# The last but one output chunk whole and ahead of the last values

## The diff under test

The last values chunk and the last but one output chunk change places in the stream. The last but one output chunk is loaded by one transfer of 1 MB, multiplied as a whole into `vo_ps` and copied by ScalarE alone, like the six before it. The product of the last values moves behind it and out of the loop, with its copy, its transpose and the copy of that in one row; then come the four additions of unit 6, and only the last unit's output chunk is loaded, multiplied and copied by quarters, its first three products ahead of its first addition. The general path shares this code and changes with it.

```diff
--- before.py
+++ after.py
@@ -43,6 +43,7 @@
     order = [("k", 0)]
     for n in range(chunks + 2):
         order += [(kind, m) for kind, m in (("k", n + 1), ("q", n), ("v", n - 1), ("o", n - 2)) if 0 <= m < chunks]
+    order[-3], order[-2] = order[-2], order[-3]
     return order
 
 
@@ -146,7 +147,7 @@
         ctx_in, bias_in, ffn_w_in = sem("ctx_in"), sem("bias_in"), sem("ffn_w_in")
         full_ctx_in, full_bias_in = sem("full_ctx_in"), sem("full_bias_in")
         weights_in = [sem(f"weights_in{i}") for i in range(RING)]
-        last_in = [[sem(f"last_in{w}_{c}") for c in range(DC)] for w in range(2)]
+        last_in = [sem(f"last_in{c}") for c in range(DC)]
         out_stored = sem("out_stored")
 
 
@@ -236,14 +237,14 @@
                 if n >= RING:
 
                     sp.wait_ge(chunk_used, n - RING + 1)
-                if n < len(ORDER) - 2:
+                if n < len(ORDER) - 1:
                     sp.dma_start(weights[:, n % RING, :], stream[n]).then_inc(weights_in[n % RING], 16)
                 else:
 
                     for c in range(DC):
                         quarter = slice(c * D, (c + 1) * D)
                         sp.dma_start(weights[:, n % RING, quarter],
-                                     stream[n][:, quarter]).then_inc(last_in[n - len(ORDER)][c], 16)
+                                     stream[n][:, quarter]).then_inc(last_in[c], 16)
                 if n == 0:
                     sp.dma_start(bias_of[fast], bias_tail).then_inc(bias_in, 16)
             for i in range(2):
@@ -384,23 +385,24 @@
                         act.wait_ge(s_shifted, u + 1)
                         act.activation(score[:], score[:], ACT.Exp).then_inc(exp_done, 1)
                     n = new_chunk(plan, v + 1)
-                    if n is not None:
+                    if n is not None and v < plan.units - 2:
                         act.wait_ge(v_done, n + 1)
                         act.copy(v_rows[:, 0:width], v_ps[:, 0:width]).then_inc(v_copied, 1)
-                    if 0 <= v < plan.units - 2:
+                    if v >= 0:
                         act.wait_ge(vo_done, v + 1)
                         act.copy(vo_rows[:], vo_ps[:]).then_inc(vo_copied, 1)
 
 
                 n = new_chunk(plan, plan.units - 1)
-                for w in range(2):
-                    for c in (0, 2):
-                        act.wait_ge(last_vo_done, DC * w + c + 1)
-                        act.copy(vo_rows[:, cols(c)], last_vo_ps[c][:, cols(c)]).then_inc(last_vo_copied[c], 1)
-                        if n is not None and (w, c) == (0, 0):
-                            act.wait_ge(v_turn_done, n + 1)
-                            act.copy(v_turned[:, n % 2, 0:plan.per_chunk, :].rearrange("p j t -> p (j t)"),
-                                     v_ps[:, 0:width]).then_inc(v_turn_copied, 1)
+                if n is not None:
+                    act.wait_ge(v_done, n + 1)
+                    act.copy(v_rows[:, 0:width], v_ps[:, 0:width]).then_inc(v_copied, 1)
+                    act.wait_ge(v_turn_done, n + 1)
+                    act.copy(v_turned[:, n % 2, 0:plan.per_chunk, :].rearrange("p j t -> p (j t)"),
+                             v_ps[:, 0:width]).then_inc(v_turn_copied, 1)
+                for c in (0, 2):
+                    act.wait_ge(last_vo_done, c + 1)
+                    act.copy(vo_rows[:, cols(c)], last_vo_ps[c][:, cols(c)]).then_inc(last_vo_copied[c], 1)
 
             general = branch(act)
             with act.If(general):
@@ -515,10 +517,9 @@
                     if u < plan.units:
                         softmax(plan, u)
 
-                for w in range(2):
-                    for c in (1, 3):
-                        dve.wait_ge(last_vo_done, DC * w + c + 1)
-                        dve.tensor_copy(vo_rows[:, cols(c)], last_vo_ps[c][:, cols(c)]).then_inc(last_vo_copied[c], 1)
+                for c in (1, 3):
+                    dve.wait_ge(last_vo_done, c + 1)
+                    dve.tensor_copy(vo_rows[:, cols(c)], last_vo_ps[c][:, cols(c)]).then_inc(last_vo_copied[c], 1)
 
             def softmax(plan, u):
                 parts = score[:].rearrange("p (r k) -> p r k", k=plan.keys)
@@ -632,12 +633,12 @@
 
 
                 at = place(kind, n)
-                if at < len(ORDER) - 2:
+                if at < len(ORDER) - 1:
                     pe.wait_ge(weights_in[at % RING], 16 * (at // RING + 1))
                 else:
                     for c in range(DC):
                         if quarter is None or quarter == c:
-                            pe.wait_ge(last_in[at - len(ORDER)][c], 16)
+                            pe.wait_ge(last_in[c], 16)
                 return weights[:, at % RING, :]
 
             def rows_of_x2(i):
@@ -765,7 +766,7 @@
                         turn(g_turn_ps, g_rows, DC).then_inc(g_turn_done, 1)
                     if v == 1:
                         begin_x2()
-                    if 1 <= v < plan.units - 1:
+                    if v >= 1:
                         pe.wait_ge(vo_copied, v)
                         pe.wait_ge(prob_turn_copied, v)
                         for c in range(DC):
@@ -782,9 +783,9 @@
                                 frees(mm)
                         mm.then_inc(s_done, 1)
                     m = new_chunk(plan, v + 1)
-                    if m is not None:
+                    if m is not None and v < plan.units - 2:
                         values(m)
-                    if 0 <= v < plan.units - 2:
+                    if v >= 0:
                         m = new_chunk(plan, v)
                         if m is not None:
                             pe.wait_ge(v_turn_copied, m + 1)
@@ -794,46 +795,36 @@
 
 
 
-                def last_by_weights(w, c):
-                    if w == 1:
-                        pe.wait_ge(last_vo_copied[c], 1)
-                    by_weights(last_vo_ps[c], "o", v_turned, plan.units - 2 + w, c).then_inc(last_vo_done, 1)
-
-                def add_last(w, c):
-                    pe.wait_ge(last_vo_copied[c], w + 1)
-                    return add_unit(plan.units - 2 + w, c)
-
-
-                pe.wait_ge(vo_copied, plan.units - 2)
+                def last_by_weights(c):
+                    by_weights(last_vo_ps[c], "o", v_turned, plan.units - 1, c).then_inc(last_vo_done, 1)
+
+                def add_last(c):
+                    pe.wait_ge(last_vo_copied[c], 1)
+                    return add_unit(plan.units - 1, c)
+
+                m = new_chunk(plan, plan.units - 1)
+                if m is not None:
+                    values(m)
+                    turn_values(m)
+                pe.wait_ge(vo_copied, plan.units - 1)
                 pe.wait_ge(g_turn_copied, plan.units)
                 pe.wait_ge(prob_turn_copied, plan.units)
-                m = new_chunk(plan, plan.units - 1)
-                if m is not None:
-                    pe.wait_ge(v_turn_copied, m)
-                last_by_weights(0, 0)
-                last_by_weights(0, 1)
-                if m is not None:
-                    turn_values(m)
-                add_last(0, 0)
-                last_by_weights(0, 2)
-                add_last(0, 1)
-                last_by_weights(0, 3)
-                add_last(0, 2)
+                for c in range(DC):
+                    add_unit(plan.units - 2, c)
                 if m is not None:
                     pe.wait_ge(v_turn_copied, m + 1)
-                last_by_weights(1, 0)
-                add_last(0, 3)
-                last_by_weights(1, 1)
-                add_last(1, 0)
-                last_by_weights(1, 2)
-                add_last(1, 1).then_inc(x2_turn_done, 1)
-                last_by_weights(1, 3)
-                add_last(1, 2)
+                last_by_weights(0)
+                last_by_weights(1)
+                last_by_weights(2)
+                add_last(0)
+                add_last(1).then_inc(x2_turn_done, 1)
+                last_by_weights(3)
+                add_last(2)
 
                 pe.wait_ge(ffn_w_lo_done, DC)
                 rows_of_x2(0)
                 forward(0, 0, (hi_hi,))
-                add_last(1, 3).then_inc(x2_turn_done, 1)
+                add_last(3).then_inc(x2_turn_done, 1)
 
             general = branch(pe)
             with pe.If(general):
```

## The computation

```python
x = x + gelu(layernorm(x) @ ((w1 @ w2.T) * sparse_mask) + b2)     # per batch row: x is 128 x 512
# cross attention, 32 heads of 128
h = rmsnorm(layernorm(x), ln_weight)
q, k, v = h @ w_q.T, ctx @ w_k.T, ctx @ w_v.T                     # each weight is 4096 x 512
prob = where(mask, softmax(where(mask, q @ k.T + position_bias, -inf)), 0)
x = x + layernorm(x) + (prob @ v) @ w_out.T                       # w_out is 512 x 4096
# feed-forward with one low-rank adapter of the batch row
x = x + layernorm(x) @ weight.T + bias + lora(layernorm(x))
```

## Baseline

| | us |
|---|---|
| median of 3 runs | 134.69 (134.35 to 134.87) |
| profiled execution, span of the slowest core (7) | 133.2 |
| spans of all cores | 129.6 to 133.2 |
| PE busy | 104.2 (78%) |
| DVE, ACT, POOL busy | 41.9, 27.9, 13.8 |
| share of DMA in the chain that ended last | 24%, of it 20% the stream |
| share of PE in that chain | 60% |

### Its profile

One profiled execution on the slowest core, in us unless ns is written; L12 is line 12 of the kernel. 1 busy time (PEld: TensorE's weight loads), 2 busy tenths in 40 slices (PEclk: granted clock), 3 DMA queues, 4 the chain that ended last, 5 costly groups with the idle time before them and its releaser, 6 DMA issues.

```text
span 133.2 us, 2347 instructions; the slowest of 8 cores (129.6 to 133.2 us)
## 1 busy us (share of the span) xinstructions
PE 104.2 (78%) x978; PEld 62.4 (47%) x978; DVE 41.9 (31%) x119; ACT 27.9 (21%) x69; POOL 13.8 (10%) x30
## 2 busy tenths in 40 slices
PE   0299999999980278697879899898846736999991
PEld 0134544343330252382727495765523603956690
DVE  0130045302968010225344414252502312040252
ACT  0320100104138000101221313233211220143320
POOL 3030000000575900000000000000000000000050
PEclk9999988859999555558999999999999998699998
DMA  2989999999999999999999999999999999993002
GB/s 74 252 254 261 324 368 325 327 352 340 337 330 354 332 345 347 352 332 340 322 345 327 332 325 349 354 325 337 345 349 335 327 354 325 257 316 143 6 0 79
DMA packets 8162, 39.28 MB, mean 295 GB/s; under 512 B 1394, under 2 KB 1778, under 8 KB 4180
## 3 DMA queue, kind: packets, MB, share of 16 engines
q1 hardware_dynamic: 7440, 38.87, 87.7%
q10 hardware_dynamic: 708, 0.22, 0.8%
HBM read 38.82 MB, written 0.26 MB: 294 GB/s over the span
## 4 chain that ended last, share of the span: by engine, by line
PE 60%; DMA 24%; issue 6%; DVE 6%; ACT 2%; DVEq 0%
DMA weights<-stream 20%; PE bank L581 13%; PE bank L684 10%; PE bank L719 9%; PE bank L735 5%; PE bank L574 5%; PE bank L780 5%; PE bank L600 4%; DMA w_sb<-w 4%; PE bank L611 3%; PE bank L606 3%; DVE g_rows L512 3%; ACT g_turned L383 1%; PE bank L595 1%; PE bank L596 1%
## 5 line engine op out<-in xcount | busy, mean ns | idle before, releaser
L684 PE MATMUL bank<-weights,ctx_tail_sb 128*32 128x128 f32 x512 | 20.2, 302 | 8.7 <-issue 6.9
L581 PE MATMUL bank<-w_sb 128*128 128x512 f32 x32 | 17.5, 710 | 6.0 <-DMA w_sb<-w 6.0
L684 PEld LDWEIGHTS bank<-weights,ctx_tail_sb 128*32 128x32 f32 x512 | 15.4, 120 | 13.8 <-issue 11.9
L581 PEld LDWEIGHTS bank<-w_sb 128*128 128x128 f32 x32 | 7.1, 229 | 14.7 <-issue 8.7
L719 PE MATMUL bank<-weights,k_turned 128*32 128x512 f32 x64 | 10.0, 681 | 3.5 <-DMA weights<-stream 3.5
L780 PE MATMUL bank<-g_turned,q_turned 128*128 128x128 f32 x64 | 10.0, 306 | 2.1 <-ACT g_turned L383 2.1
L735 PE MATMUL bank<-prob_turned,vo_rows 128*128 128x128 f32 x64 | 11.1, 306 | 0.0
L719 PE MATMUL bank<-weights,v_turned 128*32 128x128 f32 (+1 forms) x112 | 9.4, 415 | 1.4 <-DMA weights<-stream 1.4
L780 PEld LDWEIGHTS bank<-g_turned,q_turned 128*128 128x128 f32 x64 | 8.9, 215 | 3.0 <-ACT g_turned L383 1.8
L324 POOL TENSOR_TENSOR x_lo<-x_turned,x_hi 128x256 fp32r<-128x256 f32 x2 | 1.5, 734 | 80.9 <-ACT x_hi L416 80.9
L735 PEld LDWEIGHTS bank<-prob_turned,vo_rows 128*128 128x128 f32 x64 | 9.1, 208 | 1.5 <-issue 1.2
(11 more groups left out here) (103 smaller groups left out, 105.7 us busy)
## 6 DMA issues: line engine op xcount, KB each, us to landing
weights<-stream SPq DMA_DIRECT2D x30, 1024.0 KB, 23.2
w_sb<-w SPq DMA_DIRECT2D x4, 512.0 KB, 9.2
weights<-stream SPq DMA_DIRECT2D x8, 256.0 KB, 21.6
sp_mask<-sparse_mask SPq DMA_DIRECT2D x1, 1024.0 KB, 15.4
ffn_w<-ffn_weight SPq DMA_DIRECT2D x1, 1024.0 KB, 17.4
bias_tail_sb<-bias_tail SPq DMA_DIRECT2D x1, 512.0 KB, 20.4
x_rows<-x SPq DMA_DIRECT2D x1, 256.0 KB, 5.7
out<-gelu_rows SPq DMA_DIRECT2D x2, 128.0 KB, 1.8
```

The source lines that it names most:

```text
L581: mm = pe.matmul(mix_ps[c][:], w12_sb[:, d, 0, cols(c)], w12_sb[:, d, 1, :], start=d == 0, stop=d == DC - 1)
L684: mm = pe.matmul(dst[group_rows(j), 0:P], ctx_of[:, c, :], w[:, c, j, :], start=c == 0, stop=c == DC - 1)
```

## On the chip

Change in run time: +1.1%.

| | before | after |
|---|---|---|
| median, us | 134.78 (134.35 to 136.57, 4 runs) | 136.31 (136.08 to 136.51, 4 runs) |
| ratio to before, 95% interval | | 1.0108 (1.0072 to 1.0143) |
| profiled execution, span of the slowest core | 133.2 (core 7) | 134.3 (core 2) |
| spans of all cores | 129.6 to 133.2 | 129.9 to 134.3 |
| share of the stream in the chain that ended last | 20% | 24% |

A forecast was written before the change was run, and what follows sets the result against it. TensorE's work was taken to bound core 7, the stream cores like 0. TensorE's sum falling from 7.91 to 7.33 us and a stream-side gain of 0 to 1 us gave 134.2 us, 0.5 less; range 133.5 to 135.0.

The forecast's parts named there:

- TensorE's own work sets the end on core 7: On core 7, the slowest, no transfer stands in the chain behind the last query chunk; TensorE works gapless from 118.50.
- TensorE's sum falls by 0.6 us: On core 7, from 118.83 to the last alternating addition, TensorE's pieces sum to 7.33 us instead of 7.91.
- The values chunk lands 3.1 us ahead of the stream's end, the stream ends near 122.6, a gain of 0 to 1 us: Where the stream limits, as on core 0: the last values chunk is in by 119.5 to 120.6, with 5.1 us behind it.
- The strongest way to the other side: Last values chunk lags like the first quarter, landing near 121.9 on cores like 0: 135.6 us; slower by over 0.5%: 0.15.

## Review

### Why the prediction was wrong

**The main cause.** The forecast was 134.2 us, 0.5 less than before; the change took 136.31 us beside 134.78. The last long stretch of TensorE's work now begins when the last values chunk has landed as a whole, and that is only 2.6 us ahead of the stream's end on five of the cores (2.9 on one, 3.7 and 3.9 on two). On every core it is later than TensorE gets there. All eight cores wait for it, 1.01 to 2.54 us. Behind it stand 4.8 us of work in a row and 0.1 us of issue, so that with a lead of 2.6 us the forward layer starts 4.8 + 0.1 - 2.6 = 2.3 us behind the last landing. Before, the second quarter of the last but one output chunk started that stretch, 3.9 us ahead of the stream's end (120.1 against 124.0 on core 0) with 5.4 us behind it (120.11 to 125.50): 1.5 us. The difference is 0.8 us where the lead is 2.6. In the mean of the eight cores the distance rose from 1.6 to 2.5 us; about half of this rise is the late landing, for with the 1.4 to 1.5 us that a lower clock cost three of the cores taken off, the mean would be 2.0 (an estimate). With the wait alone taken away, by computing the last values from weights that had long landed, the distance was 1.0 to 1.1 us on seven cores, and the kernel took 134.23 us, ratio to before 0.9911 (0.9864 to 0.9958) against 1.0108 (1.0072 to 1.0143) for the change, each beside the kernel before on its own chip, and against 1.003 from few executions when the change was run again.

**"TensorE's own work sets the end on core 7."** True of before, where that core stood 2.3 us behind the stream's end and the others 1.2 to 1.6. It was wrongly carried over to after. There, TensorE reached the values product 2.19 us too early on core 7 itself, and at least 1.01 too early on every core.

**"TensorE's sum falls by 0.6 us."** This part held as far as it can be read. The stretch that was added up to 5.1 us (values, copy, transpose, four additions, three quarter products and the rest) measured 127.69 - 122.75 = 4.94 us by the chain of waits, from which the terms had come too (4.78 by the timeline, which starts the forward layer's first transpose 0.16 us earlier); the four additions took 0.90 in place of 1.14. But a wait of 1.0 us or more stands on every core where 0.6 us was to be saved.

**"The values chunk lands 3.1 us ahead of the stream's end, the stream ends near 122.6, a gain of 0 to 1 us."** This is the step that failed. Both numbers came from a rate, 335 GB/s as the mean of sixteen DMA engines in a window of 4 us, that ended at 122. It was taken that little moved behind it, but core 0 still moved 108 GB/s for 2 us (us, us, busy of each engine, granted clock, DMA share, GB/s):

```profile
122.00:124.00 2.00, 2.00 (x30) 1.21 (x22) 0.53 (x2) 0.27 (x1) 0.00 (x0) 1.00 0.28 108
```

The end by landings was 124.0 on that core, as issue and time to landing of the last quarter say, 1.4 us later than the rate gave. And the chunk ahead of the last one lands 2.6 us ahead of the last landing on most cores, not 3.1. The values were to be in by 119.5 to 120.6; by these two numbers it is 121.4. With 124.0 - 2.6 + 0.1 + 5.1 the same sum gives 126.6 against the 125.66 of the chain before, slower by 0.9 us; with the measured 4.94 it is 0.8. (In the one profile after, core 0 did have its values at 120.5 and started the forward layer 0.1 us earlier than before, since its stream ended at 123.05 in that execution, 0.95 us earlier. That is the scatter between executions, and no gain.) A transfer counts as landed when its slowest engine is done. In the profile after the DMA share of core 2 falls from 0.84 to 0.70 and 0.07 in windows of 2 us from 118 to 124. In the last of them three quarters land, at 122.6, 123.3 and 123.9, while a share of 0.07 is that of about one engine of sixteen, at 28 GB/s: the rest had finished, and a mean rate says nothing of the last one. The Trainium skill has it in "DMA: Bandwidth & Descriptors", section "Why a DMA increments its semaphore by 16 and not by 1": up to 16 engines finish a transfer independently, and only the full count says that all of it is there. The trace agrees.

**"The strongest way to the other side: the values lag and the kernel takes 135.6 us."** This is what happened, in kind and roughly in size: 136.31 us, with the kernel before at 134.78. The values landed with a short lead on six of the eight cores, and not on single ones. A slower kernel had a chance of 0.15 and should have been the main case, because its ground, the first quarter's landing at 119.5 with 1.75 MB behind it, was a measured landing and the opposing estimate was not. Measured at the landings, that quarter came in 4.6 us ahead of the last one (119.4 and 124.0), as much as seven quarters at 0.65 us: it had not lagged, the stream ended later than was thought. So the time came out near this rival's by another reason than the lag that it supposed.

**That the exchange of the chunks would matter, or the whole transfer.** With the old order kept and the last but one output chunk whole, the kernel took 136.44 us, ratio 1.0131 (1.0039 to 1.0224), and its last but one output chunk was waited for in the same way on seven cores; on core 0 it landed 2.6 us ahead of the end and had 5.0 us behind it. So it is not the values as such. With the last values by quarters in the changed kernel, 0.65 us of the work moved ahead of the last landing, and the ratio was 1.0035 (0.9977 to 1.0092).

**What was not foreseen: the clock.** In the profile after, the granted clock of three cores fell soon behind the wait to 0.50, 1.2 GHz, and they needed 6.1 to 6.3 us for the 4.8 us stretch. The Trainium skill, "TensorE: Matmul & The Clock Gate", section "HAM oscillation — how this bites in real kernels", says that a wait for a transfer can throttle TensorE again and the work behind it starts slow. The trace agrees for three cores; two others that waited 1.9 and 2.5 us kept the full clock. With the gap filled by two products of no use none of the eight fell, and the ratio was 1.0013 (0.9970 to 1.0056). But in a second profile of the changed kernel no core fell to half the clock either, though all eight waited 0.77 to 1.70 us, and there its median was 135.56 us beside 135.59 for the kernel before and 135.50 with one product filled in. Nor does the fall need this very wait: in the profile with the last values from landed weights it is there on one core, behind a wait of 2.01 us for an earlier chunk, and further on two in the old order with the chunk whole, and on one with the last values by quarters.

**What stays open.** The late landing is shown by the landings of each core and by the run without the wait. How much of the 1.1% is that and how much the clock is not settled: the sum gives 0.8 us of the 1.5 us between the medians, and the changed kernel was not run beside the one with the full filling. A part may be scatter: in the two profiles the mean last landing is 0.3 us later after (123.35 against 123.05). Nor was the size of the loss the same again: when both were run again, later, the medians do not differ, and the ratio of the few executions that ratios count is 1.003.

### What to carry to other kernels

Near the end of a stream, count for each transfer how long ahead of the last landing it lands and how much work stands in a row behind it; the largest of work less lead sets the end, and here quarters with 3.9 us of lead and 5.4 of work beat a whole chunk with 2.6 of lead and 4.8 of work. Take landings from issue and time to landing on the slowest DMA engine, never from a mean rate. A program that saves engine time pays only if what it waits for is there: ask on every core, not on the slowest one, when the saved engine would arrive.

### What the runs showed of the hardware

- The last transfers of 256 KB land 0.65 us apart on a core, as 256 KB at 403 GB/s would. But where three of them landed on core 2 of the changed kernel (122.6 to 123.9), the core moved 28 GB/s at a DMA share of 0.07, about one engine of sixteen. An estimate: a sixteenth of 256 KB in 0.65 us is 25 GB/s, so that the last landings are one engine's, which runs behind the others. The engines' mean says nothing of when a transfer lands.
- Behind a wait of 1.95 to 2.24 us the granted clock fell to 0.50 for about 3 us on three cores (on one of them TensorE had been busy for 0.53 of 2 us), and not on two others with waits of 1.9 and 2.5 us. Work of 4.8 us took 6.1 to 6.3 us there.
- One pair of kernels, compared twice: 136.31 beside 134.78 us the first time, 135.56 beside 135.59 the second, later. A difference of 1% between kernels of this kind can't be told from a few executions; the landings of each core say more.
